# Attention on one core: GpSimd's second mixing product placed in unit 2, VectorE's sums and the projections' parts placed in other steps

### What does this kernel compute?

```python
q = _lin(xn, Wq, bq).reshape(b, n, H, HD) / np.sqrt(HD).astype(np.float32)
k = _lin(xn, Wk, bk).reshape(b, n, H, HD)
score = jax.nn.softmax(jnp.einsum('bihd,bjhd->bhij', q, k), axis=-1)
v = _lin(xn, Wv, bv).reshape(b, n, R, HD)
out = jnp.einsum('bhij,bjrd->bihrd', score, v)
...
comp = jnp.concatenate([qv, out], axis=-1) @ Ws.T + bs
comp = jax.nn.softmax(comp, axis=3)
out = (comp * out).sum(axis=3).reshape(b, n, DIM)
...
return res2 + ffn
```

### What does the change do?

The second mixing product (`mix`) moves on GpSimd from the start of unit 3 to before the last pair sum of unit 2. VectorE's output sums move from (3,4)-(3,7) to (3,1)-(3,6), its logit sums start in (1,3), and both go by one block a step outside t = 6. The split of the maxima begins half a step later. The first statistics and moments of the projections go two steps later, the second moments into the step of the second statistics at (0,6). ScalarE's first normalization goes from (0,4) to (0,5), and its parts from (3,0) and (3,4) to (2,6) and (3,6). GpSimd takes the first root of the variances one pair sum later.

```diff
@@ -1173,7 +1173,7 @@
                             take_den(G - 1)
                         if t == 3 and s == 2 and not first:
                             mix.exps(act, G - 1)
-                        if along and (s, t) == (0, 4):
+                        if along and (s, t) == (0, 5):
                             project.normalize(act, G, (G + PAIRS_BEFORE) * PAIR, 0)
                         if along and (s, t) == (1, 2):
                             project.normalize(act, G, (G + PAIRS_BEFORE) * PAIR, 1)
@@ -1190,9 +1190,9 @@
                         if along and (s, t) == (2, 5):
                             for m in range(2):
                                 project.take_qk(act, G, m)
-                        if along and (s, t) == (3, 0):
+                        if along and (s, t) == (2, 6):
                             project.part(act, G, 0)
-                        if along and (s, t) == (3, 4):
+                        if along and (s, t) == (3, 6):
                             project.part(act, G, 1)
 
             take_rows(0, 0, None, 0)
@@ -1232,20 +1232,23 @@
 
             PLAN = {
                 (1, 1): [("denominators",)],
-                (1, 4): [("logit sums", 0, 2)],
+                (1, 3): [("logit sums", 0, 1)],
+                (1, 4): [("logit sums", 1, 2)],
                 (1, 5): [("logit sums", 2, 3)],
-                (1, 6): [("logit sums", 3, 7)],
-                (1, 7): [("logit sums", 7, 8), ("logits over denominators",)],
+                (1, 6): [("logit sums", 3, 8)],
+                (1, 7): [("logits over denominators",)],
                 (2, 0): [("query part",)],
                 (2, 1): [("maxima",)],
                 (2, 2): [("shift",)],
                 (2, 4): [("totals",)],
                 (2, 5): [("normalizers",)],
                 (2, 6): [("weights",)],
-                (3, 4): [("output", 0, 1)],
-                (3, 5): [("output", 1, 2)],
-                (3, 6): [("output", 2, 6)],
-                (3, 7): [("output", 6, 8)],
+                (3, 1): [("output", 0, 1)],
+                (3, 2): [("output", 1, 2)],
+                (3, 3): [("output", 2, 3)],
+                (3, 4): [("output", 3, 4)],
+                (3, 5): [("output", 4, 5)],
+                (3, 6): [("output", 5, 8)],
             }
 
             def group(G, first, last, along):
@@ -1257,8 +1260,8 @@
                         for h in range(2):
                             if ahead:
                                 row_max(u + 2, s % 2, t, h)
-                            if 2 * t + h < 3 and not (last and s == SLOTS - 1):
-                                split_max(u + 1, (s + 1) % 2, 2 * t + h)
+                            if 1 <= 2 * t + h < 4 and not (last and s == SLOTS - 1):
+                                split_max(u + 1, (s + 1) % 2, 2 * t + h - 1)
                         if not first:
                             for step in PLAN.get((s, t), ()):
                                 mix.step(dve, G - 1, (G - 1) // GPB, (G - 1) % GPB, *step)
@@ -1272,13 +1275,12 @@
                             joined.add(dve, 0, row_bank[0])
                         if along:
                             tile = (G + PAIRS_BEFORE) * PAIR
-                            if (s, t) == (0, 0):
+                            if (s, t) == (0, 2):
                                 project.stats(dve, G, tile, 0)
-                            elif (s, t) == (0, 1):
+                            elif (s, t) == (0, 3):
                                 project.moments(dve, G, 0)
-                            elif (s, t) == (0, 5):
+                            elif (s, t) == (0, 6):
                                 project.stats(dve, G, tile, 1)
-                            elif (s, t) == (0, 6):
                                 project.moments(dve, G, 1)
                             elif (s, t) == (3, 1):
                                 project.take_values(dve, G, tile)
@@ -1330,13 +1332,13 @@
                     u = G * SLOTS + s
                     if s == 1 and not first:
                         mix.logit_products(pool, G - 1)
-                    if s == 3 and not first:
-                        mix.mix(pool, G - 1)
                     for k in range(TB // 2):
+                        if s == 2 and k == 3 and not first:
+                            mix.mix(pool, G - 1)
                         pairs(u, s, k, first and (s == 0 or (s == 1 and k % 2 == 0)))
                         if k % 2 == 1:
                             quads(u, s, k // 2)
-                        if along and s == 0 and k == 0:
+                        if along and s == 0 and k == 1:
                             project.rstd_of(pool, G, 0)
                         if along and s == 0 and k == 2:
                             project.rstd_of(pool, G, 1)
```

### What did one profiled run look like?

How to read it: one execution, slowest core, us unless ns; L and a number is a source line. 1 busy time by engine, 2 the same in 40 slices (tenths; PEclk the granted TensorE clock), 3 DMA queues, 4 the chain that set the end, 5 groups by cost and what they waited for, 6 DMA issues and landing times. The chain is left out here.

```text
span 1269.1 us, 27494 instructions
## 1 busy us (share of the span) xinstructions
PE 1195.8 (94%) x7869; PEld 557.9 (44%) x7869; DVE 952.9 (75%) x2115; ACT 755.2 (60%) x1463; POOL 955.1 (75%) x561
## 2 busy tenths in 40 slices
PE   4599999999999999999999999999999999977897
PEld 4144444444444444444444444444444444425675
DVE  5676778787878777787778787787878787677852
ACT  4056666666666666666666666666666666644443
POOL 4257888898888889888888898888888888863321
PEclk9589999999999999999999999999999999988999
DMA  4324544454444444444444344444444444330000
GB/s 115 115 70 98 115 93 103 94 114 101 100 98 98 99 96 105 97 104 99 111 97 101 88 114 101 109 102 103 99 102 99 102 96 106 63 67 1 23 19 25
DMA packets 60372, 115.52 MB, mean 91 GB/s; under 512 B 6656, under 2 KB 25568, under 8 KB 60336
## 3 DMA queue, kind: packets, MB, share of 16 engines
q0 software_dynamic: 18784, 67.70, 28.1%
q1 hardware_dynamic: 40770, 47.04, 11.5%
q10 hardware_dynamic: 782, 0.33, 0.1%
HBM read 22.51 MB, written 8.39 MB: 24 GB/s over the span
## 5 line engine op out<-in xcount | busy, mean ns | idle before, releaser
L1214 DVE TENSOR_REDUCE rowmax<-row_bank 128x1 f32<-128x512 f32 x1024 | 667.6, 684 | 229.9 <-PE row_bank L971 224.9
L1161 ACT ACTIVATE prob<-col_bank 128x512 f32<-128x512 f32 x1024 | 555.1, 594 | 284.3 <-PE col_bank L990 283.3
L1000 PE MATMUL out_bank<-prob,v_op 128*64 128x512 f32 x2048 | 535.9, 593 | 0.3 <-ACT prob L1161 0.2
L1321 POOL TENSOR_TENSOR addend<-prob 128x1024 f32<-128x1024 f32 x128 | 318.8, 2491 | 76.5 <-ACT prob L1161 76.1
L1321 POOL TENSOR_TENSOR quad<-prob 128x1024 f32<-128x1024 f32 x128 | 336.0, 2625 | 32.6 <-ACT prob L1161 32.5
L971 PE MATMUL row_bank<-k_op,q_op 72*64 72x512 bf16 x2048 | 332.7, 389 | 20.6 <-DMA v_op<-v_all 12.1
L990 PE MATMUL col_bank<-q_op,k_op 74*64 74x512 bf16 x2048 | 325.6, 384 | 9.3 <-ACT prob L1161 7.6
L990 PEld LDWEIGHTS col_bank<-q_op,k_op 74*64 74x64 bf16 x2048 | 120.9, 109 | 255.0 <-ACT prob L1161 152.3
L971 PEld LDWEIGHTS row_bank<-k_op,q_op 72*64 72x64 bf16 x2048 | 124.9, 109 | 155.4 <-DVE rowmax L1214 57.2
L1000 PEld LDWEIGHTS out_bank<-prob,v_op 128*64 128x64 f32 x2048 | 161.4, 136 | 56.6 <-ACT prob L1161 1.3
L1326 POOL DMA_DIRECT2D quad<-addend x128 | 112.8, 881 | 77.5 <-POOL addend L1321 72.9
(11 more groups left out here) (197 smaller groups left out, 821.9 us busy)
## 6 DMA issues: line engine op xcount, KB each, us to landing
quad<-addend POOLq DMA_DIRECT2D x128, 512.0 KB, 5.4
v_op<-v_all SPq DMA_DIRECT2D x64, 256.0 KB
k_op<-k_parts SPq DMA_DIRECT2D x64, 144.0 KB
q_op<-q_parts SPq DMA_DIRECT2D x192, 48.0 KB
q_parts<-along_parts SPq DMA_DIRECT2D x11, 192.0 KB, 2.2
k_parts<-along_parts SPq DMA_DIRECT2D x33, 64.0 KB, 2.1
out<-y_out SPq DMA_DIRECT2D x8, 256.0 KB, 2.3
q_op<-max_rows SPq DMA_DIRECT2D x64, 4.0 KB
```

The costliest lines, as they stand in the source:

```text
L1000: last = nc.tensor.matmul(out_bank[ih * VW:(ih + 1) * VW, :], v_op[slot][:, t, :], halves(prob[:, t, :])[:, :, ih, :], start=(t == 0), sto ...
L1161: nc.scalar.activation(prob[:, t, h * HALF:(h + 1) * HALF], col_bank[h][:, :], ACT.Exp).then_inc(exp_done, 1)
L1214: nc.vector.tensor_reduce(rowmax[:, parity, t, h:h + 1], row_bank[h][:, :], AX.X, ALU.max).then_inc(max_done, 1)
L1321: pool.tensor_tensor(dst, prob[:, 2 * k, :], prob[:, 2 * k + 1, :], ALU.add).then_inc(pair_done, 1)
```

### What were the times without the change?

| what | value |
| --- | --- |
| median of 3 runs | 1270.24 us (1269.43 to 1271.02) |
| profiled execution, its span | 1270.81 us, 1269.1 us |
| TensorE matmul busy, mean granted clock | 94%, 0.978 |
| VectorE, GpSimd, ScalarE busy | 75%, 75%, 60% |
| regular step, from one start of the value products to the next | 1.73 us |
| two row maxima in such a step | 1.29 us |
| step at t = 6, with denominators and turned output | 3.43 us |
| step into unit 2 | 1.99 us |
| step at the second normalization, (1,2) to (1,3) | 2.22 us |
| GpSimd idle before unit 2's last pair sum | 2.80 us |
| two additions of the projections' values in (3,1) | 0.28 and 0.18 us |

### What did the forecast say?

TensorE was taken to bound the attention stage, with 1.73 us a regular step. Savings of 12.5 + 7 + 4 - 4 = 19.5 us, less 2.5 us for shifting waits, gave 1253 us, range 1245 to 1265.

### Faster or slower?

New time over old: 0.9866, so faster.

The kernel after takes 1253.52 us (median of four runs, 1251.10 to 1255.01); the kernel before took 1270.50 us in its four runs. The ratio is 0.9866, with a 95% interval from 0.9855 to 0.9878: 17.0 us less.

What follows compares the result with a forecast made beforehand.

Steps and rivals of the forecast that it cites:

- The main cause: Unit 3, groups with projections: GpSimd's 4.06 us product delays ScalarE's rest; the step 1.25 us too long goes, saving 12.5 us.
- The step into unit 0: Takes 2.20 us, 0.47 us too long, from two output sums before the split maxima; about 7 us saved in 15 groups.
- The step into unit 2: Takes 1.99 us, 0.26 us too long; one logit sum leaves it, saving about 4 us.
- The 0.5 us of the second normalization: Unit 1: the 0.5 us that ScalarE's second normalization costs was forecast to stay.
- The new cost: Step (3,1): output sum beside projection additions and two split maxima exceeds 0.44 us free; about 0.4 us in ten groups, 4 us.
- the reserve: Whole kernel: 2.5 us taken off the forecast saving for waits that shift.
- the strongest way to the other side: First normalization behind GpSimd's second pair sum delays (0,6)'s exponentials, five output sums saturate VectorE: 2 us a group, about 1273 us.

### Why was the prediction right?

The forecast of 1253 us met the measured 1253.5 us. The mechanism that it named holds, and its terms were close one by one, with errors of up to 1.8 us that partly offset each other. A step is here the time from one block's product with the values on TensorE to the next; a regular one takes 1.73 us, and a long one, in which TensorE also makes a unit's denominators, about 3.5 us.

The main cause was named and holds. In a group that carries projections, ScalarE takes a bfloat16 part of a projection's result from a rest that GpSimd has to finish first. GpSimd's second mixing product, 4.06 us ahead of unit 3's pair sums, made that rest late; ScalarE waited 1.7 us for it, and the next step of TensorE took 2.98 us in place of 1.73, in ten groups: 12.5 us forecast, 12.5 us in the traces. With the product moved alone the kernel took 1258.1 us against 1270.7 us; with ScalarE's two parts moved alone, the waiting one into a long step, and the product left in place, 1258.7 us. The forecast put the gain down to both moves together. They are two cures for one wait, and either is enough: in that step the other adds nothing. The moves are not equal elsewhere. The first load of row maxima in a group is issued 6.25 us after the group's first value product in the kernel before, 7.5 us after it with the parts moved alone, 5.1 us with the product alone and 5.4 us with both; in one execution with the parts alone such a load came too late and cost 3.9 us.

The step into unit 0 was said to be 0.47 us too long because two output sums stood right before the split of the maxima: 7 us. It fell from 2.20 to 1.73 us in 14 groups (the forecast counted 15), 6.6 us. With the sums alone put back it took 2.05 us, so with everything else moved their place is worth 0.32 of the 0.47 us; what made the other 0.15 us is not shown, and the split of the maxima, half a step later now, was not tried alone. The step into unit 2, 1.99 to 1.73 us, gave 3.6 us of a forecast 4. That it is the logit sum taken out of the step before was argued from the trace, where that sum and the scaling by the denominators behind it, 0.42 and 0.43 us, stood between two pairs of row maxima; the split of the maxima begins half a step later there too, and no run tells the two apart. The 0.5 us of the second normalization stayed, as forecast: 2.23 us for its step before, 2.24 us after (means of the ten groups).

The new cost was put at 4 us, 0.4 us in ten groups, for an output sum beside the projections' additions in one step of unit 3. The lengths that the forecast gives for it, 0.61 and 0.46 us against 0.44 us free, would make it 0.63 us rather than 0.4. The step grew from 1.73 to 2.01 us in ten groups: 2.8 us. The other four regular steps with an output sum did not grow, although the sum's row has 0.61 us and only 0.44 us are free. VectorE's round of two maxima and a sum took 1.72 us there (456.55 to 458.27 us), just within the 1.73, since each row of the trace begins before the one ahead of it has ended: the sum starts at 457.74 us, 0.09 us before the maxima's row ends. Lengths of neighbouring rows can't simply be added.

The step that failed is the reserve: 2.5 us for waits that shift, where the traces show 4.3 us (1.5 in the first group, 1.4 in group 14, 1.4 in 28 steps that grew by 0.05 us). The first of these is half of what the forecast had named as the strongest way to the other side: the first normalization waiting behind GpSimd's second pair sum, which together with a saturated VectorE was to cost 2 us in every group. The normalization does wait 1.8 us in every group, 17.8 us in ten groups, and it costs nothing in these ten, since it falls into a long step, in which TensorE has 3.5 us of work of its own. Only the first group lacks that work, and there the step took 3.26 us in place of 1.73. The second is a GpSimd transfer issue that is 1.36 us late in the kernels before and after alike; only with the logit sum one step earlier did it reach TensorE. With both costs taken out the kernel took 1251.2 us.

The terms come to 15.6 us in the traces against the forecast 17.0; the spans differ by 16.2 us and the medians by 17.0. Single runs of the kernel after lie 3.9 us apart, so that the two numbers meet to half a microsecond is luck; the 95% interval of the ratio puts the gain at 15.5 to 18.4 us.

The Trainium skill, "Perfetto Trace Analysis", section "Identifying the Most-Contended Engine", warns that matmul busy share doesn't tell how far a kernel is from its limit, since matmuls are pipelined. This case's traces agree: the share went from 94% to 95% while the time fell by 1.3%, and of the 1.25 us that a late part cost, only 0.74 us showed as TensorE's idle time before. The Trainium skill, on the same page, section "Optimizing Scalar/DVE Operations", says that breaking up instructions may help where an engine that isn't saturated makes others idle. The runs bear on it only in part: with two blocks in one instruction right before unit 0 the step took 2.05 us, with the sums spread over five steps and the long one 1.73 us, but the sums were moved as well as broken up, and the step with the projections' additions grew by 0.28 us.

### What carries over to other kernels?

A wait costs what is left of it after the step that it falls into: here 1.7 us of ScalarE's waiting cost 1.25 us of TensorE's time in a regular step, and 1.8 us cost nothing in a long one. So list the steps of the bounding engine with their lengths, take the excess of each over its own work as the price list of a change, and look separately at the first and last round of every loop, where a long step may be missing. When two moves cure the same wait, count it once, try each alone, and look at what else each of them shifts before keeping one or both.

### What did the runs show of the hardware that was not expected?

GpSimd's transfer issues are late at the same three places in all six traces (both kernels and the four experiments): counted from the start of the attention the 61st, 114th and 120th, with about 1.33, 1.95 and 1.33 us of idle time before them where the others after the first group have about 0.6. The traces don't show what GpSimd does in that time.

In the profiled execution of the kernel before with ScalarE's two parts moved alone, one load of the row maxima landed late in group 11, and TensorE idled (the load's issue, and the scores that waited for it):

```profile
810.40 0.74 SPq L931 DMA_DIRECT2D q_op<-max_rows  x1
...
817.40 0.62 PE L990 MATMUL col_bank<-q_op,k_op 74*64 74x512 bf16 x4 [2.12 <-DMA q_op<-max_rows]
```

The load was issued 8.28 us after the group's first value product, where the kernel before issues it after 6.20 us and the kernel after after 5.30 us in the same group, and TensorE went on 7.0 us after the issue. By estimate from these numbers, with the same 7.0 us it would have come 0.2 us late from its place of before and in time from its place after; without that load the scores would have started at about 815.1 us. So the later parts had a share in this wait. Why the transfer took 7.0 us is not shown.

Then the granted clock fell. Busy time by engine, granted clock (PEclk), DMA share and GB/s in three stretches of that execution:

```profile
814.00:818.00 4.00, 1.88 (x14) 0.66 (x12) 1.29 (x2) 1.54 (x4) 2.45 (x2) 1.00 0.19 35
818.00:822.00 4.00, 4.00 (x20) 1.55 (x16) 1.51 (x5) 1.66 (x4) 4.00 (x2) 0.57 0.69 131
822.00:828.00 6.00, 6.00 (x47) 3.01 (x43) 4.73 (x10) 4.24 (x9) 5.02 (x3) 1.00 0.30 98
```

TensorE was busy for 1.88 of the 4 us up to 818 us, 2.12 of them idle in one piece. From 818 to 822 us the mean granted clock was 0.57, most of that stretch at 1.2 GHz, and from 822 us it was 2.4 GHz again. The steps opened by blocks 6 and 7 of unit 0 took 4.18 and 3.88 us there, where the groups after it show 1.73 and 2.43: a single wait of about 2 us for a load cost 3.9 us.
